# The chunk-to-chunk state recursion of a diagonal state-space layer, moved from VectorE into PSUM accumulation on TensorE

**Profiler page.** How to read it: one execution, slowest core, us unless ns; L and a number is a source line. 1 busy time by engine, 2 the same in 40 slices (tenths; PEclk the granted TensorE clock), 3 DMA queues, 4 the chain that set the end, 5 groups by cost and what they waited for, 6 DMA issues and landing times.

```text
span 726.1 us, 12220 instructions
## 1 busy us (share of the span) xinstructions
PE 621.3 (86%) x4331; PEld 546.2 (75%) x4331; DVE 581.7 (80%) x1085; ACT 333.6 (46%) x618; POOL 309.1 (43%) x185
## 2 busy tenths in 40 slices
PE   4565555757799849999999999999999999999984
PEld 0453444545688848898998998999999999999973
DVE  3689999999534336789899899889889889889864
ACT  0746555556001023356456346346346446456423
POOL 3456666663245631125324334334334334334333
PEclk9567887687989968999999999999999999999996
DMA  7639930000356420001011011011011011012101
GB/s 214 178 92 248 253 76 0 0 0 0 79 143 161 130 74 1 1 1 59 6 53 58 16 42 58 20 38 58 24 34 58 27 31 58 29 30 59 31 28 59
DMA packets 58167, 45.81 MB, mean 63 GB/s; under 512 B 24205, under 2 KB 55570, under 8 KB 58138
## 3 DMA queue, kind: packets, MB, share of 16 engines
q1 hardware_dynamic: 56778, 45.41, 22.2%
q10 hardware_dynamic: 1360, 0.01, 0.1%
HBM read 32.79 MB, written 12.61 MB: 63 GB/s over the span
## 4 chain that ended last, share of the span: by engine, by line
PE 66%; DVE 18%; DMA 6%; issue 5%; POOL 2%; ACT 1%; DVEq 1%; SPq 1%; ACTq 0%; POOLq 0%
PE ps L1004 36%; PE ps L1151 25%; DVE bn L731 6%; PE ps L1129 4%; DMA toep<-toep_d 3%; DVE nmr L765 3%; DVE mv L721 2%; DMA h<-in_L_attn_x_dram 1%; DVE h L761 1%; DVE ym L771 1%; DMA mod_d<-modr 1%; POOL rstd L493 1%; DMA sa_t<-mod_d 1%; DVEq L731 1%; DVE mv L725 0%
## 5 line engine op out<-in xcount | busy, mean ns | idle before, releaser
L653 ACT ACTIVATE gel<-ps,fc1b_c 128x512 f32<-128x512 f32 x128 | 87.7, 686 | 194.9 <-PE ps L1004 127.0
L1151 PE MATMUL ps<-fc_hi,hid_hi 128*128 128x256 f32 x512 | 145.5, 284 | 0.2
L1151 PE MATMUL ps<-fc_lo,hid_hi 128*128 128x256 f32 x512 | 144.2, 282 | 0.0
L1151 PE MATMUL ps<-fc_hi,hid_lo 128*128 128x256 f32 x512 | 143.2, 280 | 0.0
L527 POOL TENSOR_TENSOR xr<-s,xr 128x1024 f32<-128x1024 f32 (+1 forms) x17 | 38.7, 2276 | 171.5 <-DVE s L948 171.5
L1004 PE MATMUL ps<-g_hi,fc_hi 128*128 128x512 f32 x256 | 103.3, 404 | 3.5 <-DVE g_lo L896 3.5
L920 DVE CAST hid_hi<-gel 128x512 fp32r<-128x512 f32 x128 | 81.8, 639 | 27.5 <-ACT gel L653 27.0
L1004 PE MATMUL ps<-g_hi,fc_lo 128*128 128x512 f32 x256 | 101.5, 396 | 0.0
L1004 PE MATMUL ps<-g_lo,fc_hi 128*128 128x512 f32 x256 | 101.4, 396 | 0.0
L1151 PEld LDWEIGHTS ps<-fc_hi,hid_hi 128*128 128x128 f32 x512 | 96.3, 188 | 4.6 <-DVE hid_lo L896 1.1
L1151 PEld LDWEIGHTS ps<-fc_lo,hid_hi 128*128 128x128 f32 x512 | 96.3, 188 | 3.4
(11 more groups left out here) (134 smaller groups left out, 1261.2 us busy)
## 6 DMA issues: line engine op xcount, KB each, us to landing
h<-in_L_attn_x_dram SPq DMA_DIRECT2D x16, 512.0 KB, 5.7
toep<-toep_d SPq DMA_DIRECT2D x32, 256.0 KB, 4.1
xr<-in_L_attn_x_dram SPq DMA_DIRECT2D x16, 512.0 KB, 4.4
out_dram<-tb SPq DMA_DIRECT2D x15, 512.0 KB, 3.2
toep_d<-kpad SPq DMA_DIRECT2D x2, 2048.0 KB, 12.2
w_raw<-in_L_attn_fc_w_dram SPq DMA_DIRECT2D x8, 256.0 KB, 4.1
wm<-in_L_wmod_dram SPq DMA_DIRECT2D x1, 1024.0 KB, 8.3
wm<-in_L_wmod_dram SPq DMA_DIRECT2D x1, 512.0 KB, 4.0
```

Source lines behind the costliest of these rows:

```text
L653: act.activation(gel[:, m % 2, :], f1[:, m % 2, :], ACT.Gelu, bias=fc1b_c[:, m:m + 1]).then_inc(gelu_done, 1)
L1151: last = pe.matmul(by_batch(acc)[:, b, :], g[:, ring, b * P:(b + 1) * P], w[:, m, :], start=m == 0 and n == 0 and b % 2 == 0, stop=m == MB ...
```

**Timings so far.**

| | us |
|---|---|
| measured time, median of 3 runs (lowest to highest) | 726.79 (725.47 to 728.47) |
| span of the profiled execution (the only time given of that execution) | 726.1 |
| sweep over the groups, in the trace | about 45 to 190 |
| from one group to the next in the sweep | 9.33 |
| Toeplitz stage, then feed-forward stage | about 190 to 255, 255 to 726 |
| VectorE busy in each 20 us of the sweep | 19.6 to 19.7 |
| TensorE's granted clock in such stretches, share of full | 0.67 to 0.83 |
| ScalarE's four calls for z of a group, or for zh | 2.07 each |
| GpSimd: z times a, 128x1024; rstd, 128x8 | 2.35; 1.65 |
| VectorE 128x1024: ym from SBUF operands; h plus PSUM | 1.21; 1.21 |

**Computes.**

```python
h = _layernorm(x) * (1 + ca) + sa
u = _layernorm(h, norm1_w, norm1_b)           # B=4, T=2048, C=256
E = exp(-(tau * dt)[:, None] * t[None, :])    # 64 decaying modes
K = mix @ E                                   # one kernel of 2048 taps per channel
y = causal_convolution(u, K) + D * u          # by FFT in the reference
h = h + y
# then GELU feed-forward, gates, the linear chain and tanh
```

**Modification.** The recursion is formed in PSUM. For each batch entry three matmuls replace one: `w_z[:, top]` with the group before (K = 128), the diagonal decay `w_d` with the old states, which now lie in `st[bot]` (K = 64), accumulated onto it; and `w_z[top, bot]` with the first 64 tokens of the group (K = 64), into the upper half. PSUM then holds what `st` held. VectorE's carry is gone, VectorE's product with `mixw` reads PSUM, and ScalarE copies the lower half of PSUM into `st[bot]` as the old states of the next group; in ScalarE's order the copy now stands between z(t+2) and zh(t). Group 0 uses `w_0` and group 1 has no decay term. TensorE's sweep is unrolled.

```diff
-            def half_states_of(k, par):
+            def states_of(k, par):
                 act.wait_ge(z_mm, k + 1)
-                if after(k - 2):
-                    act.wait_ge(y_mul, k - 1)
-                act.copy(st[bot, par, :, :], z_bank(par)[bot, :, :]).then_inc(st_done, 1)
+                act.copy(st[bot, par, :, :], z_bank(par)[top, :, :]).then_inc(st_done, 1)
...
             def step(t, par):                       # ScalarE
-                if live(t - 2):
-                    half_states_of(t - 2, par)
                 if live(t + 2):
                     z_of(t + 2, par)
+                if live(t - 1) and not (isinstance(t, int) and t in (1, G)):
+                    states_of(t - 1, 1 - par)
                 if live(t):
                     zh_of(t, par)
...
             def rest_of(t, par):                    # VectorE
-                if live(t - 2):
-
-                    v.wait_ge(z_mm, t - 1)
-                    if after(t - 3):
-                        v.wait_ge(carried, t - 2)
-                        v.wait_ge(y_mul, t - 2)
-                    v.scalar_tensor_tensor(st[top, 1 - par, :, :], st[top, par, :, :], d_g[:, 0:1], z_bank(par)[top, :, :],
-                                           ALU.mult, ALU.add).then_inc(carried, 1)
...
-                    v.wait_ge(st_done, t - 1)
+                    v.wait_ge(z_mm, t - 1)
+                    if after(t - 3) and not (isinstance(t, int) and t == G + 1):
+                        v.wait_ge(st_done, t - 2)
...
-                    v.tensor_tensor(ym[:, par, :, :], st[:, par, :, :], over_batches(mixw[:, :]), ALU.mult) \
+                    v.tensor_tensor(ym[:, par, :, :], z_bank(par), over_batches(mixw[:, :]), ALU.mult) \
...
                 pe.wait_ge(zh_done, k + 1)          # TensorE, states_of(k)
                 if after(k - 2):
+                    pe.wait_ge(y_mul, k - 1)
                     pe.wait_ge(st_done, k - 1)
-                    pe.wait_ge(carried, k - 1)
                 for b in range(B):
-                    last = mm(z_bank(par)[:, b, :], w_z[:, :], group(zh, k)[:, b, :], True, True)
+                    if isinstance(k, int) and k == 0:
+                        last = mm(z_bank(par)[:, b, :], w_0[:, :], group(zh, k)[top, b, :], True, True)
+                        continue
+                    alone = isinstance(k, int) and k == 1
+                    mm(z_bank(par)[top, b, :], w_z[:, top], group(zh, k - 1)[:, b, :], True, alone)
+                    if not alone:
+                        mm(z_bank(par)[top, b, :], w_d[bot, :], st[bot, 1 - par, b, :], False, True)
+                    last = mm(z_bank(par)[bot, b, :], w_z[top, bot], group(zh, k)[top, b, :], True, True)
                 last.then_inc(z_mm, 1)
...
-            sweep(pe, step, **dict(FIRST_STEPS, last=G))
+            for t in range(FIRST_STEPS["first"], G + 1):
+                step(t, t % 2)
```

More of the change, by code:

```diff
@@ L123, in adaln_block @@
         st = tile(early, "st", [P, 2, B, C], side="right")
+        w_d = tile(early, "w_d", [P, HALF], side="right")
         ym = tile(early, "ym", [P, 2, B, C], side="right")
@@ L126, in adaln_block @@
         w_z = tile(early, "w_z", [P, P], side="right")
+        w_0 = tile(early, "w_0", [HALF, P], side="right")
         e_y = tile(early, "e_y", [P, P], side="right")
-        d_g = tile(early, "d_g", [HALF, 1], side="right")
         kpad = tile(early, "kpad", [P, KB, P - 1], side="right")
@@ L201, in adaln_block @@
         z_done, za_done, h_done, zh_done = sem("z_done"), sem("za_done"), sem("h_done"), sem("zh_done")
-        z_mm, st_done, carried, y_mul, y_mm, y_added = sem("z_mm"), sem("st_done"), sem("carried"), sem("y_mul"), sem("y_mm"), sem("y_added")
+        z_mm, st_done, y_mul, y_mm, y_added = sem("z_mm"), sem("st_done"), sem("y_mul"), sem("y_mm"), sem("y_added")
         conv_mm, conv_added, p_added = sem("conv_mm"), sem("conv_added"), sem("p_added")
@@ L472, in _ @@
             alone(pool.memset(kpad[:, :, :], 0.0))
+            alone(pool.memset(w_0[:, 0:HALF], 0.0))
             alone(pool.memset(f_all[bot, :, :], 1.0))
-            alone(pool.memset(st[top, 0, :, :], 0.0))
             alone(pool.memset(gk[:, :, :], 0.0))
@@ L492, in step @@
                     pool.wait_ge(ve_both, t + 3)
+                    if isinstance(t, int) and t == G - 1:
+                        pool.wait_ge(zh_done, t - 1)
                     pool.tensor_tensor(rstd[:, par, kinds(t), :], ve[:, kinds(t), :], mhalf[:, kinds(t), :], ALU.pow) \
@@ L862, in _ @@
             v.wait_ge(wz_tr, 1)
-            v.tensor_copy(w_z[:, :], tr[:, 0, 0:P]).then_inc(wz_done, 1)
+            v.tensor_copy(w_z[:, :], tr[:, 0, 0:P])
+            v.tensor_copy(w_0[:, HALF:P], tr[top, 0, HALF:P]).then_inc(wz_done, 1)
             v.wait_ge(decay_done, 1)
             v.wait_ge(ident_set, 1)
-            v.tensor_copy(d_g[:, :], decay[top, 2, 1:2]).then_inc(dg_done, 1)
+            v.tensor_scalar(w_d[bot, :], ident[bot, bot], decay[bot, 2, 1:2], None, ALU.mult).then_inc(dg_done, 1)
             v.tensor_tensor(dcol[:, 0, :], dcol[:, 0, :], dcol[:, 1, :], ALU.mult).then_inc(k_step, 1)
```

**Effect.** The kernel now needs 1.3% more time.

The changed kernel took 736.33 us (735.44 to 737.12, four runs) against 727.47 us for the kernel before (four runs): ratio 1.0126, 95% interval 1.0112 to 1.0140, so 8.9 us or 1.3% slower. Its profiled execution took 735.44 us; its span is 733.7 us, 7.6 longer than the span of before.

The account below looks back on a forecast made before the run. The prediction took a ring through VectorE's nmr, ScalarE and GpSimd, 9.33 us a step, to bound the sweep. It summed 726.8 + 2 (clock, twelve steps) + 2.5 (last groups) to about 731 us, range 725 to 738.

Parts of the forecast that it names:

- no gain in the steady sweep: Sweep: taking 1.27 us a step off VectorE gains about nothing, since that work lies outside the 9.33 us ring.
- The ring: Sweep step: nmr, ScalarE's z, GpSimd's z product, last statistics, rstd, GpSimd's h addition, nmr's end; 9.33 us with hand-overs.
- last statistics: Sweep step: link between GpSimd's z product and rstd, put at about 0.6 us.
- The clock in steady steps: Sweep: partly lowered TensorE clock makes the states chain 9.3 to 10 us; 0 to 0.4 a step, about 2 over twelve.
- The end: Last groups, GpSimd's share over: last states end 2 to 7 us later, Toeplitz stage waits; 2.5 us taken.
- The case for the other side: Sweep: nmr passes GpSimd's addition, steps lose 0.6 us, TensorE keeps full clock; about 720 us; chance of faster 0.13.
- the lighter step: Sweep step in which nmr might get ahead of GpSimd's addition, each step losing 0.6 us.

**Why the prediction had the direction right and the size wrong.**

The forecast was 731 us, 4 us slower, from three claims: no gain in the steady sweep, about 2 us lost there to TensorE's clock, and 2.5 us lost at the end of the sweep. Measured were 8.9 us.

**The main cause.** The change turns the states into a chain over two engines: TensorE's 24 passes (4.71 us, where one product of 8 passes took 1.89), ScalarE's copy (1.00), zh behind it in ScalarE's order (2.07), the next states; 7.9 us a group. While GpSimd's share runs, a longer ring of 9.33 us a step (nmr, z, GpSimd's product, rstd, GpSimd's addition, nmr) hides it. In the last groups that ring is over and the chain alone sets the pace: from the end of the nmr of group 14 to the first Toeplitz product it took 19.1 us after (172.88 to 191.97) and 13.6 before (172.30 to 185.94), 5.4 us more. That is 2.5 us because zh of group 14 stood behind a copy that waited for TensorE's passes, 1.8 because zh of group 15 came 7.9 instead of 6.1 us later, and about 1.1 from there on. With the single product put back in the changed kernel, and all else of the change left, the same stretch took 12.6 us and the kernel 727.19 us, the time of before (ratio 1.0002, 0.9986 to 1.0017). With only zh moved ahead of the copy the stretch took 16.35 us and the kernel 734.37. So without the passes ScalarE's order cost nothing; with them it cost about 2 of the 8.9 us.

**No gain in the steady sweep: right, and for the reason given.** The small nmr of 128x8 does not run beside GpSimd's addition: in the changed kernel it took 2.30 us and ended with it in every step but two, in which no addition was running. VectorE's 98% busy share in the sweep held that standing still. With VectorE's carry alone left out of the kernel before, the time did not move (727.81 us, ratio 1.0004). With one wait more, which lets nmr go before GpSimd's addition, nmr took 0.15 to 0.17 us and the time fell to 721.24 us from the kernel before and to 721.35 from the changed one. The Trainium skill's page "SBUF — State Buffer", section "SBUF: two separate sides", calls the port pair that VectorE and GpSimd share an exclusive lock, held for a whole instruction, where the VectorE operation has two SBUF inputs; the traces agree, with nmr at 2.30 us behind the addition and 0.16 ahead of it. The ring has a second link of this kind, which the forecast's "last statistics" passed over: the first small sum of mv, 128x8, took 0.95 us where the next took 0.16, and ended with GpSimd's product of z and a (122.30 and 122.27 us). No run took that link out.

**The clock in steady steps: wrong.** The forecast charged up to 0.4 us a step for a partly lowered clock. Granted were 0.91 to 1.00 of full (2.4 GHz) where it had been 0.67 to 0.83, with TensorE's records filling 14.5 to 17.3 of 20 us instead of 10.8 to 14.4. The chain stayed at 7.9 us under the 9.33 of the step, and the steady steps lost nothing: from the nmr of group 3 to that of group 14 it took 101.9 us in both kernels. This term should have been 0, except at the sweep's beginning: there the clock was 0.50 to 0.54, the 16 passes for group 1 took 8.42 us, VectorE waited about 4 us for the outputs behind them, and the sweep lost 1.4 us (from 0.8 ahead at 60.44 us to 0.6 behind at 71.02). With the single product put back, 8 passes at that place took 3.62 us and nothing was lost there.

**The end: mechanism right, size too small.** This is the step that failed. The forecast saw that nothing would hide the chain in the last groups, but out of its own span of 2 to 7 us it took 2.5, on the ground that the two 64-row products may overlap; 5.4 us were measured. They do overlap: they start 0.01 us apart. But that was no reason for a low figure. The forecast had reckoned 5.3 us for the 24 passes (three times the 8 passes of 1.89 would be 5.67) and 8.7 us for a group; they took 4.71 and 7.9, cheaper than reckoned, and the end still cost 5.4. What was not worked out is the pace that the chain replaces: groups had come 6.1 us apart there, and zh had followed nmr at once. The Trainium skill's page "TensorE: Matmul & The Clock Gate", section "Part 3: Packing small matmuls — row/col tiling", states that matmuls in different tiles of the array run concurrently; the trace agrees in the start times, and 4.71 against 5.67 us puts what it gave, by an estimate from the 1.89, at about 1 us a group.

**What stays open.** In the spans, 7.6 us are 6.0 up to the Toeplitz stage (-0.8 up to the nmr of group 2, +1.4 in the step behind it, +5.4 at the end) and 1.5 within that stage, which nothing in the change touches. Of the rest of the 8.9, 0.9 us is that the profiled execution was the fastest of the four (735.44 against 736.33). The 0.8 us at the start is within the scatter: the nmr of group 2 ended at 61.25 us in the kernel before, at 59.90 in the kernel before with TensorE's sweep unrolled, and at 60.44 in the changed one. The Toeplitz stage took 86.45 to 88.05 us in the profiles of five kernels with the single product and 87.76 to 88.51 in three with the three products. Of the 1.5 us, TensorE waited 0.4 longer for the stage's loads (8.8 instead of 8.4) and was busy 1.0 longer, at a granted clock of 0.83 instead of 0.86. Unrolling TensorE's sweep alone did not move the time (727.23 us, ratio 0.9996). Whether the 1.5 us belongs to the change or is scatter is not settled.

**The case for the other side.** The forecast's way to a faster kernel was that nmr gets ahead of the addition in the lighter step. That did not happen by itself; it took the added wait.

**What to carry to other kernels.**

An engine that looks full may be standing in another engine's shadow: compare a tiny operation's length with what it takes alone, and with the operation of the other engine at whose end it ends, before taking work off it. A recursion moved to another engine is a chain with every hand-over and every instruction that stands in order between two of its links; price it for the stretch where nothing else hides it, the first and last iterations above all. In an engine's list, keep work that the chain's next link does not need out of its way.

**What was unexpected of the hardware.**

The exclusion between VectorE and GpSimd goes both ways: in the kernel before with the added wait, where VectorE's `ym` product from two SBUF operands began 0.32 us earlier, GpSimd's addition took 3.11 us instead of 2.34; in the changed kernel with the same wait, where `ym` reads PSUM, the addition took 2.36 us beside it. With nmr let go, the steady groups came 7.9 us apart in the changed kernel and 8.8 in the kernel before, but the sweep's beginning gave 3.3 us of that back and its end 6.8, so the two times are the same (721.35 and 721.24 us).

TensorE's records filled the 12 us from 46 to 58 us wholly, and the granted clock there was 0.50, the lower level of 1.2 GHz; in the kernel before they filled 10.6 of the same 12 us at 0.80, and in the changed kernel's sweep the clock was 1.00 with TensorE busy for 14.5 of 20 us.
